# Gate logits in a graph-network and mixture-of-experts kernel: gate weights stationary in four column tiles, tokens streaming

### What is the reference?

```python
x = x + gnn(layernorm(x), adj, W1, W2, W3)      # three layers: (adj*adj) @ (h @ W), relu between them
h = layernorm(x).reshape(8192, 128)             # tokens
logits = h @ gate_w + gate_b                    # gate_w: 128 x 8
probs = softmax(logits)
idx = argmax(probs); prb = max(probs)
pos = running count of the tokens of the same expert, kept = pos < 1280
buf[idx, pos] = h                               # 8 experts x 1280 slots
y = relu(buf @ w1[e] + b1[e]) @ w2[e] + b2[e]
x = x + y[idx, pos] * prb * kept
```

### Which lines change?

The 128 x 8 gate weights become the stationary operand, padded with zeros to 32 columns, and sit four times side by side in the array's columns, one copy for each graph of the group; the tokens of each graph stream past their copy. The logits so come out turned (32 rows for each graph, 128 tokens wide). ScalarE copies them to SBUF, and one transpose turns them back, to where VectorE reads them. In TensorE's list the logits now stand after one chunk of layer e instead of two, the transpose back after three, and the counts after the turn of layer e instead of ahead of it.

```diff
+    GCOL = P // GB
-        gate_sb = sb("gate_sb", [P, E])
+        gate_sb = sb("gate_sb", [P, GCOL])
+        logit_t = sb("logit_t", [P, P])
-        ps_logit = ps_s[:, 0:GB * E].rearrange("p (g e) -> p g e", g=GB)
+        ps_logit_t = ps_s[:, P:2 * P]
+        ps_logit = ps_s[:, 2 * P:3 * P].rearrange("p (g e) -> p g e", g=GB)[:, :, 0:E]
...
-            sp.dma_start(gate_sb[:, :], gate_w).then_inc(small_in, 16)
+            sp.wait_ge(gate_zero, 1)
+            sp.dma_start(gate_sb[:, 0:E], gate_w).then_inc(small_in, 16)
...
             nc.gpsimd.memset(ident[:, :], 0.0).then_inc(consts, 1)
+            nc.gpsimd.memset(gate_sb[:, :], 0.0).then_inc(gate_zero, 1)
...
+            def gate_logits(g):                                   # ScalarE
+                act.wait_ge(logit_t_done, g.times(1, 1))
+                nc.scalar.copy(logit_t[:, :], ps_logit_t).then_inc(logit_t_set, 1)
...
                 if not first:
                     gate_t(i + -1)
+                    gate_logits(i + -1)
                     gate_exp(i + -1)
...
             gate_t(Step(0, NG - 1, 2))
+            gate_logits(Step(0, NG - 1, 2))
             gate_exp(Step(0, NG - 1, 2))
...
                 for j in range(GB):                               # TensorE
-                    op = mm(ps_logit[:, j, :], xn2_t[:, j * P:(j + 1) * P], gate_sb[:, :], start=True, stop=True)
-                op.then_inc(logit_done, 1)
+                    op = mm(ps_logit_t[j * GCOL:(j + 1) * GCOL, :], gate_sb[:, :], xn2_t[:, j * P:(j + 1) * P],
+                            start=True, stop=True, tile_position=(0, j * GCOL))
+                op.then_inc(logit_t_done, 1)
+
+            def gate_logits_turned(g):
+                pe.wait_ge(logit_t_set, g.times(1, 1))
+                nc.tensor.transpose(ps_s[:, 2 * P:3 * P], logit_t[:, :], ident[:, :]).then_inc(logit_done, 1)
...
-                layer_e(i, range(J2 // 2))
+                layer_e(i, range(1))
                 if not first:
                     gate_logits(i + -1)
-                layer_e(i, range(J2 // 2, J2))
+                layer_e(i, range(1, J2 - 1))
+                if not first:
+                    gate_logits_turned(i + -1)
+                layer_e(i, range(J2 - 1, J2))
                 if not last:
                     layer_c(i + 1, range(J1 - 1))
+                layer_e_turned(i)
                 if not first:
                     gate_counts(i + -1)
-                layer_e_turned(i)
...
             gate_t(end, True)
             gate_logits(end, True)
+            gate_logits_turned(end)
```

More of the change, by code:

```diff
@@ L100, in adj_gnn_moe_kernel @@
     DROP = float(1 << 20)
-    assert W == 512 and NG % 2 == 0 and NG >= 8 and J2 == 4 and E % 2 == 0 and E >= 4 and S == 3 and W <= CAP - BLOCKS[0][1] * P and CAP % P == 0 and E * CAP % (CLEARS * P * GB) == 0 and J1 == 2 and (2 * S) % RING == 0 and FC <= 4
+    assert GCOL == 32 and E <= GCOL and W == 512 and NG % 2 == 0 and NG >= 8 and J2 == 4 and E % 2 == 0 and E >= 4 and S == 3 and W <= CAP - BLOCKS[0][1] * P and CAP % P == 0 and E * CAP % (CLEARS * P * GB) == 0 and J1 == 2 and (2 * S) % RING == 0 and FC <= 4
     slots = nc.dram_tensor("slots", (E * CAP, ROW), F32, kind="Internal").ap()
@@ L233, in adj_gnn_moe_kernel @@
         t_done, xn2_t_set, logit_done = sem("t_done"), sem("xn2_t_set"), sem("logit_done")
+        gate_zero, logit_t_done, logit_t_set = sem("gate_zero"), sem("logit_t_done"), sem("logit_t_set")
         below_set, expo_set, prob_set = sem("below_set"), sem("expo_set"), sem("prob_set")
```

### What does the profiler show before the change?

How to read it: one execution, slowest core, us unless ns; L and a number is a source line. 1 busy time by engine, 2 the same in 40 slices (tenths; PEclk the granted TensorE clock), 3 DMA queues, 4 the chain that set the end, 5 groups by cost and what they waited for, 6 DMA issues and landing times.

```text
span 424.9 us, 8406 instructions
## 1 busy us (share of the span) xinstructions
PE 397.0 (93%) x2632; PEld 353.6 (83%) x2632; DVE 331.9 (78%) x1142; ACT 215.8 (51%) x423; POOL 186.5 (44%) x191
## 2 busy tenths in 40 slices
PE   7999999999999999999999988999999999999900
PEld 6889888888888988888888867899989999999900
DVE  5688888888888888888878756279988988988750
ACT  3445545444454554544445430377757757775710
POOL 2211442452443245245224323316646756874761
PEclk9999999999999999999999999799999999999965
DMA  7882221312212231131121023132224334330000
GB/s 231 333 277 75 82 64 56 100 50 59 90 58 79 62 99 44 56 92 43 52 59 49 22 56 87 44 95 72 77 73 138 100 109 115 122 97 14 26 22 16
DMA packets 51177, 36.08 MB, mean 85 GB/s; under 512 B 4744, under 2 KB 45675, under 8 KB 51152
## 3 DMA queue, kind: packets, MB, share of 16 engines
q1 hardware_dynamic: 40208, 25.98, 20.8%
q0 software_dynamic: 4608, 6.64, 4.6%
q10 hardware_dynamic: 6336, 3.15, 2.6%
HBM read 19.52 MB, written 19.17 MB: 91 GB/s over the span
## 4 chain that ended last, share of the span: by engine, by line
PE 84%; issue 4%; POOL 4%; DVE 3%; DMA 2%; ACT 1%; SPq 1%; POOLq 0%
PE bank L965 15%; PE bank L969 15%; PE bank L966 15%; PE bank L1196 14%; PE bank L1017 7%; PE bank L993 3%; PE bank L1092 3%; PE bank L1076 2%; PE bank L1164 2%; POOL out L487 2%; PE bank L1003 2%; PE bank L1005 2%; PE bank L1004 2%; PE bank L1053 2%; POOL slots L452 1%
## 5 line engine op out<-in xcount | busy, mean ns | idle before, releaser
L487 POOL DMA_INDIRECT out<-y,res_row x80 | 87.5, 1094 | 56.3 <-DVE y L935 34.6
L452 POOL DMA_INDIRECT slots<-row,slot_no x64 | 63.3, 989 | 87.8 <-DVE slot_no L781 61.0
L619 ACT ACTIVATE hid<-bank,b_e 128x512 f32<-128x512 f32 (+1 forms) x96 | 56.4, 617 | 43.2 <-PE bank L969 42.7
L1196 PE MATMUL bank<-w_sb,hid 128*128 128x128 f32 x640 | 75.4, 275 | 0.0
L1196 PEld LDWEIGHTS bank<-w_sb,hid 128*128 128x128 f32 x640 | 73.4, 192 | 0.0
L533 ACT ACTIVATE h_h<-bank 128x512 fp32r<-128x512 f32 x64 | 38.3, 598 | 62.2 <-PE bank L969 62.2
L965 PE MATMUL bank<-ah_h,gw_h 128*128 128x512 f32 x128 | 53.2, 416 | 0.3 <-DVE h_l L696 0.3
L969 PE MATMUL bank<-ah_l,gw_h 128*128 128x512 f32 x128 | 51.5, 402 | 0.0
L423 POOL TENSOR_TENSOR rstd<-ve,minus_half 128x4 f32<-128x4 f32 x16 | 16.5, 1033 | 78.9 <-DVE ve L665 78.9
L966 PE MATMUL bank<-ah_h,gw_l 128*128 128x512 f32 x128 | 50.1, 391 | 0.0
L696 DVE SCALAR_TENSOR_TENSOR h_l<-bank,h_h 128x512 fp32r<-128x512 f32 x64 | 43.4, 682 | 2.7 <-ACT h_h L533 1.4
(11 more groups left out here) (122 smaller groups left out, 858.3 us busy)
## 6 DMA issues: line engine op xcount, KB each, us to landing
slots<-no_row SPq DMA_DIRECT2D x4, 1320.0 KB, 8.0
taken<-slots SPq DMA_DIRECT2D x16, 264.0 KB, 3.0
row<-in_x SPq DMA_DIRECT2D x16, 256.0 KB, 3.0
out<-row SPq DMA_DIRECT2D x16, 256.0 KB, 3.1
xin<-in_x ACTq DMA_DIRECT2D x12, 256.0 KB, 2.8
w_in<-in_L_ffn_w SPq DMA_DIRECT2D x8, 256.0 KB, 3.4
w_sb<-in_L_ffn_w SPq DMA_DIRECT2D x8, 256.0 KB, 2.9
out<-y,res_row POOLq DMA_INDIRECT x80
```

The source lines that it names most:

```text
L452: nc.gpsimd.indirect_dma_start(out=slots, out_offset=bass.IndirectOffsetOnAxis(slot_no[g.slot()][:, j:j + 1], 0), in_=row[g.slot()][:, j, ...
L487: nc.gpsimd.indirect_dma_start(out=out_rows, out_offset=bass.IndirectOffsetOnAxis(res_row[n.slot(3)][:, t:t + 1], 0), in_=y[n.slot(3)][:, ...
L619: nc.scalar.activation(hid[:, k, 0:c], ps_h[k % 4][:, 0:c], ACT.Relu, bias=b1_e[e.slot()][:, k:k + 1]).then_inc(hid_set, 1)
L1196: op = mm(ps_y[n.slot()][:, t * P:(t + 1) * P], hid[:, k, t * P:(t + 1) * P], w2_sb[e.slot()][:, k, :], start=k == 0 and t == 0, stop=k == ...
```

### How fast was the old version?

| | |
|---|---|
| median of 3 runs | 429.5 us (429.03 to 430.11) |
| the profiled execution | 426.64 us, span on the core 424.9 us, granted TensorE clock 0.971 |
| TensorE matmul (PE) busy | 397.0 us, 93% |
| weight loads (PEld) busy | 353.6 us, 83% |
| VectorE (DVE) busy | 331.9 us, 78% |
| ScalarE (ACT) busy | 215.8 us, 51% |
| GpSimd (POOL) busy | 186.5 us, 44% |
| the chain that ended last | PE 84%, issue 4%, POOL 4%, DVE 3%, DMA 2% |
| the gate logits' matmuls (L1092) | 128 records of 256 ns (median), 38.6 to 262.7 us |

### What did the forecast say?

The prediction took TensorE, nearly always at work, to wait for VectorE's later low half: 0.45 us in each of 15 steps, 6.8 us, plus about 0.7 us at the end. It gave 437.5 us, range 430 to 444.

### Faster or slower?

Change in run time: +2.1%.

| | before | after |
|---|---|---|
| median | 429.68 us (429.03 to 430.11) | 438.56 us (437.46 to 439.9) |
| ratio | | 1.0214, 95% interval 1.0178 to 1.025 |
| profiled execution, its span | 426.64, 424.9 us | 437.89, 436.1 us |
| one steady step (start of layer f to the next, mean of 14) | 15.08 us | 15.62 us |

The kernel is 8.9 us slower by the medians. The first lines to read are those of TensorE in one step, which answer to the earlier trace rows; columns as there.

The account below looks back on a forecast made before the run.

Parts of the forecast that it names:

- TensorE's logits fall from 0.80 to 0.25 us, and the transpose back costs 0.1: Sixteen-group stage, TensorE: column tiles side by side replace eight passes, so its own work falls about 0.45 us a step.
- The logits wait about 0.25 us for their copied input: TensorE's logits, behind one chunk of layer e through at 158.58, wait for ScalarE's copy, done at 158.73: about 0.25 us.
- The routing starts 0.7 us later: VectorE's routing, behind the later logits, two more chunks and the transpose, starts near 160.95 instead of 160.26.
- The counts, behind four transposes, start the slot numbers 0.45 us later, and TensorE, which comes to the low half at about the old time, waits for it: VectorE's slot numbers start near 163.25 instead of 162.77; layer c's low half comes 0.45 us later, and TensorE's third matmul waits.
- 0.45 us in each of 15 steps: Group loop: the wait for the low half lengthens each of 15 steps by 0.45 us, 6.8 us in all.
- About 0.7 us at the end, where copy and transpose lie bare: End of the sixteen-group stage: the logits' copy and transpose back lie bare, adding about 0.7 us once.

### Why was the prediction right, and where it was off?

The main cause: TensorE came to wait for VectorE in every step, because the change moved two steps of the gate, above all the counts, to later places in TensorE's list. VectorE does the routing (2.0 us), the slot numbers (0.9 us) and then the low half of the next group's layer c (`ah_l`) in order, and before the change that low half ended 0.08 us before TensorE took it, so there was no room. After it, TensorE's weight loads stood idle for `ah_l` for 8.9 us instead of 3.4, and a step of the group loop grew from 15.08 to 15.62 us, 7.5 us over 14 steps of the 8.9 us by which the median rose (429.7 to 438.6 us). The kernel before with the counts moved and nothing else took 438.9 us against 430.2, with the same 8.9 us of idle time.

Point by point:

- **TensorE's logits fall from 0.80 to 0.25 us, and the transpose back costs 0.1.** The two figures were estimates that no row of the kernel before gave. Measured with the new form in the old places, where no wait hides it, the logits take 0.45 us of TensorE's time, 0.09 of it a late start, and the transpose with the slower start behind it about 0.1. In all TensorE saves 0.22 us a step, half of the 0.45 that were forecast. The Trainium skill, "TensorEngine Tiling (Array Packing)", section "Performance Considerations", names this very swap, with four-fold column tiling, where the free dimension of the right-hand (here the moving) operand is 32; here it is 8. The trace agrees that the swap saves TensorE time, 0.45 us against 0.80. The kernel's time went the other way.
- **The logits wait about 0.25 us for their copied input.** They started 0.21 us late, but only 0.12 us of it was this wait; 0.09 us is the form's own late start, which stays when the input is long ready. The forecast's own rows give 0.15 us (158.73 less 158.58).
- **The routing starts 0.7 us later.** Counted from the gate's transposes, it started 3.50 us after them instead of 2.81: 0.69. Right. But most of this cost nothing, because the next point already set the end.
- **The counts, behind four transposes, start the slot numbers 0.45 us later, and TensorE, which comes to the low half at about the old time, waits for it.** The slot numbers started 5.74 us after the gate's transposes instead of 5.32. TensorE could have taken the low half 6.99 us after them, against 6.97 before, so what it saved was used up ahead of that, and it waited 0.37 us. This is the step that carries the result: the kernel before with only the counts moved, and the logits as they were, had a step of 15.53 us. Putting the counts back in the changed kernel gave 433.5 us and 15.31; putting the logits back to their old place as well, 432.3 us and 15.19.
- **0.45 us in each of 15 steps.** 0.53 in 14 of them; the fifteenth, a shorter one, became 0.1 us shorter. The missing 0.1 is a term that the prediction did not have: with the padded weights and the copy of the logits, which shift the tiles behind them in SBUF, the matmuls of layers d and b, of which nothing was changed, took 7.92 us a step (with layers f and a) instead of 7.80. With the new form in the old places, laying these two tiles behind all others brought 7.81 us and a step of 15.09 us back, on another chip.
- **About 0.7 us at the end, where copy and transpose lie bare.** The stretch behind the last layer f grew by 2.4 us. Of this, 0.86 us lie between the last gate's transposes and the first expert matmul. That is near the estimate, but does not bear it out: the same piece grew by 1.6 us with only the counts moved, without any copy or transpose, and shrank by 0.4 us with the new form in the old places. The other 1.5 us, ahead of these transposes, were left out of the sum with GpSimd: it takes the last group's power only after the scatter of the group before, and that scatter starts when the slot numbers are there. With only the counts moved, this piece grew by the same 1.5 us.

GpSimd at the end of the first stage, before the change and then after it (start us, us; the last layer f starts at 253.42 and 262.25):

```profile
253.69 1.04 POOL L452 DMA_INDIRECT slots<-row,slot_no  x1 [7.58 <-DVE slot_no L781]
...
258.56 1.05 POOL L459 TENSOR_TENSOR row<-ve,minus_half 128x4 f32<-128x4 f32 x1
```

```profile
263.57 1.03 POOL L458 DMA_INDIRECT slots<-row,slot_no  x1 [8.58 <-DVE slot_no L793]
264.91 0.97 POOL L458 DMA_INDIRECT slots<-row,slot_no  x1 [0.30 <-issue]
266.18 1.45 POOL L458 DMA_INDIRECT slots<-row,slot_no  x1 [0.30 <-issue]
...
268.92 1.05 POOL L465 TENSOR_TENSOR row<-ve,minus_half 128x4 f32<-128x4 f32 x1
```

The scatter starts 1.32 us after the last layer f instead of 0.27, which is 1.05 of the 1.5 us; the rest is mostly one scatter of 1.45 us among those of 0.97. TensorE's transposes wait for the tokens that VectorE makes with this power: 2.4 us instead of 1.2.

So the direction and the time (437.5 forecast, 438.6 measured) held, and the wait was the one named. That the sum came so close is partly luck. Its own terms give 7.5 us, or 437.0; left out were about 1.7 us for the slower pace behind the shifted addresses and 1.5 us for GpSimd, while the fifteenth step was counted with 0.45 us that it did not cost, and VectorE's delay came out as 0.42 us instead of 0.45. TensorE's saving, taken twice too large, did not enter the sum, as VectorE sets the step. The saving itself is small but there: in the old places, with the old addresses and the probability's two operations taken between the slot numbers on VectorE, nine of 14 steps took 14.91 to 14.96 us, below the 15.07 and more of the kernel before. The whole of that kernel, 428.65 us against 428.95, is within its interval of no change.

### What carries over to other kernels?

A faster product on the busiest engine is worth only what the engine that it feeds can follow: before moving a small operation later, look at the idle time ahead of its reader in that reader's own list, and at what stands behind that reader (here 0.5 us of idle time, and a low half that arrived 0.08 us before it was needed). Change the form and the place one at a time: here the move of five tiny matmuls cost 8.7 us, and the form by itself, in the old places and with the other tiles where they were, nothing that could be measured (429.2 us against 429.0). Laying new or larger tiles behind the others keeps every other address, and so leaves one thing less to explain.

### What did the runs show of the hardware that was not expected?

Four products in column tiles cost TensorE more than the time that they hold it. In the old places, with their input copied 0.64 us earlier, they start 0.32 us behind the matmul before them, where an ordinary one starts 0.23 us behind; from there they hold TensorE for 0.36 us.

TensorE's pace went with the place of operands in SBUF. With 96 bytes a partition more for the gate weights (24 columns of 4 bytes) and 512 for the copy of the logits ahead of later tiles, the untouched stretch from layer f to the gate's transposes took 7.91 to 7.95 us in the steady steps, against 7.78 to 7.84 in all kernels with the old addresses, new form or old, at a granted clock of 1.00. (The kernel whose VectorE took the low half ahead of the slot numbers is left out, as a wait lies in its stretch.) The slower pace is there in the very first step too, ahead of any column-tiled matmul: eight distances in a row between the starts of layer d's matmuls take 1.87 to 1.88 us instead of 1.83. Matmuls of the expert stage kept their 0.70 us for three in all kernels. The run with the addresses put back was on another chip than the one with them shifted, so the chip is not ruled out there; the old form and the shifted new form on one and the same chip gave 7.81 and 7.92. Which tile it is, and which address it wants, stays open.
